# Moving the quadratic products of a pair of tiles two steps earlier, with their helpers

### What is the reference?

```python
x = x + 0.5 * ffn(layernorm(x), w_fc, w_proj)       # 512 -> 2048 -> 512
x = x + attn(layernorm(x), W, b)
x = x + 0.5 * ffn(layernorm(x), w_fc, w_proj)

def attn(x, W, b):
    q, k, v = split(x @ W + b, 3)
    qn = q / norm(q, axis=1)                         # over the 2048 tokens of a batch
    kn = k / norm(k, axis=1)
    return qn * sum(kn * v, axis=1)                  # one value for each feature

def ffn(x, w_fc, w_proj):                            # weights become -g, 0 or g
    h = gelu(bitlinear(x, w_fc))                     # bitlinear: layer norm, absmax rounding, matmul
    return bitlinear(h, w_proj)
```

### What was edited?

The eight products of each pair go from steps 11, 13, ..., 25 to 9, 11, ..., 23, and VectorE's terms follow them. The mean row's matmuls go from step 9 to step 8. Its copy by ScalarE goes from the end of step 10 to the beginning of step 9, ahead of that step's GELU. `quad_scale` goes from steps 27 and 28 to 25 and 26, `quad_scale_end` from 30 to 28. On GpSimd, halving the diagonal blocks goes ahead of `post(2n)` of the first tile of the pair, the loads of the third block's rows go ahead of `rows_F(2n + 2)`, and the last row load goes ahead of `rows_A` in the second tile. Nothing is computed that was not computed before, and nothing is left out.

```diff
--- before.py
+++ after.py
@@ -307,7 +307,7 @@
                     self.row, self.high, self.low = (8, 10), (9, 11), (10, 12)
                     self.gram, self.add = (13, 14, 15, 15), (14, 15, 16, 16)
 
-        Q_STEP = [11, 13, 15, 17, 19, 21, 23, 25]
+        Q_STEP = [9, 11, 13, 15, 17, 19, 21, 23]
 
         def quad_of(n, s):
 
@@ -517,6 +517,8 @@
                     load_row(o, 0, 2, 18)
                 if nxt:
                     rows_F(2 * n + 1)
+                if r == STEPS:
+                    load_row(o, 1, 3, 20)
                 if gram:
                     rows_A(n - 1, 0 if n == 1 else 2, SUB)
                 if n in (1, 2):
@@ -526,8 +528,7 @@
                     pool.wait_ge(g_lo, DC * (o + 1))
                     load_row(o, 0, DC, 0)
                     load_row(o, 1, 2 * DC, 0)
-                if r == STEPS:
-                    load_row(o, 1, 3, 20)
+                    halve_diagonal(o)
                 post(2 * n)
                 if n < NT - 2:
                     if n == NT - 4:
@@ -536,6 +537,8 @@
                 if r == 0:
                     load_row(o, 0, DC + 1, 4)
                     load_row(o, 1, 2 * DC + 1, 3)
+                    load_row(o, 0, DC + 2, 8)
+                    load_row(o, 1, 2 * DC + 2, 7)
                 if r == STEPS:
                     rsqrt(ip[:], prod[:], red_chain, s_pow, o, RC)
                 if nxt:
@@ -543,14 +546,14 @@
                 if n == 1:
                     load_WT(3)
                     load_WT(4)
-                if r == 0:
-                    load_row(o, 0, DC + 2, 8)
-                    load_row(o, 1, 2 * DC + 2, 7)
-                    for h in range(2):
-                        for c in range(DC):
-                            last = nc.gpsimd.tensor_scalar(GD[o][:, h, c, :], GH[o][:, h, c, c * P:(c + 1) * P],
-                                                           0.5, None, ALU.mult)
-                    last.then_inc(gd_ready, 1)
+
+            def halve_diagonal(o):
+
+                for h in range(2):
+                    for c in range(DC):
+                        last = nc.gpsimd.tensor_scalar(GD[o][:, h, c, :], GH[o][:, h, c, c * P:(c + 1) * P],
+                                                       0.5, None, ALU.mult)
+                last.then_inc(gd_ready, 1)
 
             def load_row(o, slot, block, terms):
                 wait(pool, qd, QN * o + terms)
@@ -738,7 +741,7 @@
                                                        id16[:])
                             k += 1
                     last.then_inc(gt_ready, 1)
-                if r == 9:
+                if r == 8:
                     pe.wait_ge(gt_saved, 2 * (o + 1))
                     pe.wait_ge(mu_diag, o + 1)
                     for c in range(DC):
@@ -920,7 +923,9 @@
                             SQ[:].bitcast(F16)[:, k * P:(k + w) * P].rearrange("p (c d) -> p c d", c=w), ACT.Copy)
                         k += w
                     last.then_inc(gt_saved, 1)
-                if r == 10:
+            def mean_row(o, r):
+
+                if r == 9:
                     act.wait_ge(mrow_ready, o + 1)
                     nc.scalar.activation(mu_row[o], SQ[:], ACT.Copy).then_inc(mrow_saved, 1)
 
@@ -958,6 +963,7 @@
 
             def tile(n, with_gram, with_q, nxt, hooks=None):
                 for s in range(STEPS):
+                    mean_row(*quad_of(n, s))
                     hidden(STEPS * n + s - DELAY, SUB * (n - 1) + s // 4 if s % 4 == 0 else None)
                     rows(n, s, with_gram, with_q, nxt)
                     quad(*quad_of(n, s))
@@ -1288,9 +1294,9 @@
                     k = Q_STEP.index(r - 2)
                     term(o, 4 * k + 2, mu_row[o], QW[o][1], 4 * DC + k, s_qw[1], k, mrow=True)
                     term(o, 4 * k + 3, mu_row[o], QW[o][0], 3 * DC + k, s_qw[0], k, mrow=True)
-                if r in (27, 28):
-                    quad_scale(o, r - 27)
-                if r == 30:
+                if r in (25, 26):
+                    quad_scale(o, r - 25)
+                if r == 28:
                     quad_scale_end(o)
 
             def term(o, t, a, w, col, loaded, load, gu=0, mrow=False, scale=1.0):
```

### What does the profiler show before the change?

How to read it: one execution, slowest core, us unless ns; L and a number is a source line. 1 busy time by engine, 2 the same in 40 slices (tenths; PEclk the granted TensorE clock), 3 DMA queues, 4 the chain that set the end, 5 groups by cost and what they waited for, 6 DMA issues and landing times.

```text
span 1047.9 us, 16829 instructions
## 1 busy us (share of the span) xinstructions
PE 1020.6 (97%) x5178; PEld 483.5 (46%) x5178; DVE 792.2 (76%) x1423; ACT 749.4 (72%) x1637; POOL 432.5 (41%) x1114
## 2 busy tenths in 40 slices
PE   3999999999999999999999999999999999999998
PEld 1444444445454455544544544444444444444443
DVE  7989788787868678888688786688776767766645
ACT  6876777796868656687587685565877767766875
POOL 0538556363638336444173133244422334333310
PEclk9999999999999999999999999999999999999999
DMA  9576868689667748666557587577567767756764
GB/s 360 111 137 116 176 121 170 85 164 164 128 118 129 153 97 148 107 113 117 95 110 123 91 160 122 112 161 122 120 138 126 140 132 131 146 105 110 140 128 111
DMA packets 436777, 139.80 MB, mean 133 GB/s; under 512 B 425936, under 2 KB 425936, under 8 KB 436176
## 3 DMA queue, kind: packets, MB, share of 16 engines
q1 hardware_dynamic: 430560, 123.00, 62.1%
q0 software_dynamic: 4576, 15.73, 5.7%
q10 hardware_dynamic: 1552, 0.01, 0.1%
HBM read 25.17 MB, written 8.39 MB: 32 GB/s over the span
## 4 chain that ended last, share of the span: by engine, by line
PE 81%; DVE 7%; POOL 3%; issue 3%; DMA 3%; ACT 2%; SPq 1%; DVEq 0%; POOLq 0%; ACTq 0%
PE A L644 35%; PE H L593 17%; PE HY L593 8%; PE S L688 7%; PE HG L593 4%; PE S L662 3%; PE H L585 2%; DMA Gacc<-WT 2%; PE SQ L662 1%; PE SQ L759 1%; DVE scratch L1304 1%; DVE scratch L1143 1%; ACT xT L975 1%; DVE X L1151 1%; DVE stA L1049 1%
## 5 line engine op out<-in xcount | busy, mean ns | idle before, releaser
L644 PE MATMUL A<-wp,scratch 128*128 128x512 fp8e4 x1984 | 468.1, 379 | 1.1 <-DVE X L1151 0.7
L644 PEld LDWEIGHTS A<-wp,scratch 128*128 128x128 f16 x1984 | 193.8, 98 | 236.3 <-issue 2.2
L1143 DVE SCALAR_TENSOR_TENSOR scratch<-scratch,kap 128x512 f16<-128x512 f32 x256 | 191.3, 748 | 102.9 <-ACT scratch L895 101.7
L593 PE MATMUL H<-wf,xT 128*128 128x512 fp8e4 x960 | 227.3, 379 | 2.1 <-DMA xT<-scratch 0.9
L895 ACT ACTIVATE scratch<-scratch,kap 128x512 f16<-128x512 f32 x256 | 185.2, 723 | 8.3
L902 ACT ACTIVATE scratch<-scratch 128x512 fp8e4<-128x512 f32 x256 | 157.9, 617 | 0.0
L593 PEld LDWEIGHTS H<-wf,xT 128*128 128x128 f16 x960 | 92.7, 98 | 111.8 <-DVE HG L1131 3.3
L593 PE MATMUL HY<-wf,xT 128*128 128x512 fp8e4 x480 | 123.2, 379 | 0.0
L479 POOL TENSOR_TENSOR g_half<-g_tot 128x8 f32<-128x8 f32 x31 | 9.6, 309 | 270.7 <-ACT scratch L902 270.7
L887 ACT ACTIVATE scratch<-scratch,hscale 128x512 f32<-128x512 f32 x60 | 43.4, 723 | 106.0 <-DVE scratch L1137 105.9
L887 ACT ACTIVATE scratch<-HY,hscale 128x512 f32<-128x512 f32 x60 | 41.0, 684 | 78.8 <-PE HY L593 78.7
(11 more groups left out here) (270 smaller groups left out, 1489.2 us busy)
## 6 DMA issues: line engine op xcount, KB each, us to landing
out<-X SPq DMA_DIRECT2D x32, 256.0 KB, 2.4
X<-x POOLq DMA_DIRECT2D x14, 512.0 KB, 5.1
X<-wfT SPq DMA_DIRECT2D x4, 1024.0 KB, 9.8
scratch<-scratch SPq DMA_TRANSPOSE x256, 3.2
qT<-WT POOLq DMA_DIRECT2D x12, 256.0 KB, 4.1
Gacc<-WT POOLq DMA_DIRECT2D x12, 256.0 KB, 3.9
X<-wpT SPq DMA_DIRECT2D x2, 1024.0 KB, 15.9
scratch<-wpT SPq DMA_DIRECT2D x2, 1024.0 KB, 20.2
```

Source lines behind the costliest of these rows:

```text
L593: last = nc.tensor.matmul(dst[:], xT_block(G // 2, rows, h, c), wf[:, G % 2, block, c, :], start=start and c == 0 and h == 0, stop=False, ...
L644: last = nc.tensor.matmul(A_of(u)[:], GT[:, Q % T_RING, 4 * h + f, :], wp[:, 4 * j + f, :], start=(first and f == 0 and h == 0), stop=(las ...
L1143: V.scalar_tensor_tensor(g[:, D:2 * D], gf[:, Q % G_RING, :], kap[:, 0:1], g[:, 0:D], ALU.mult, ALU.subtract).then_inc(lo_done, 1)
```

### How fast was the old version?

| | value |
|---|---|
| time, median of 3 | 1048.21 us (1047.89 to 1048.36) |
| the profiled execution, its own time | 1049.75 us |
| its span in the trace | 1047.9 us |
| TensorE matmul busy | 1020.6 us, 97% |
| VectorE busy | 792.2 us, 76% |
| ScalarE busy | 749.4 us, 72% |
| GpSimd busy | 432.5 us, 41% |
| chain that ended last | PE 81%, DVE 7%, POOL 3%, issue 3%, DMA 3%, ACT 2% |
| granted TensorE clock | full, mean 1.0 |

### What happened to the run time?

Change in run time: +0.85%.

| | before | after |
|---|---|---|
| time, median | 1048.70 us (6 runs, 1047.89 to 1049.60) | 1057.57 us (6 runs, 1056.01 to 1060.06) |
| ratio after to before | | 1.0085, 95% interval 1.0072 to 1.0097 |
| span of the profiled execution | 1047.9 us | 1054.9 us |
| TensorE matmul busy | 1020.6 us | 1023.0 us |
| mean granted clock | 1.0 | 0.998 |

The change made the kernel slower by 0.85%, some 9 us. The instructions are the same 16829; what differs are the waits and the clock.

What follows compares the result with a forecast made beforehand. TensorE, busy 97% of the span, was taken as the bound, so only part of its 2.9 us of waits could be won. 0.5 to 1.0 us won, 0.2 to 0.6 us lost: 1048.2 to 1047.7 us, range 1046.2 to 1049.6 us.

Steps and rivals of the forecast that it cites:

- The distance from product to term to load is two steps before and after, so this wait moves and probably stays: Second pair: products wait 1.1 us until VectorE, itself waiting for its row of W, has read SQ; expected to stay.
- the 1.1 us in the second pair: TensorE's wait at products of the second pair until VectorE has read SQ; forecast to move and probably stay.
- the 2.9 us of its waits in the pairs: TensorE's waits in both pairs' windows, 0.8 + 0.3 and 1.1 + 0.7 us; only part of these can be won.
- The mean row, whose copy would end just when the first product was due: Copy ends near 341.5 us, first product due at 341.57 us; both pairs may lose 0.1 to 0.3 us.
- The projection's wait for VectorE's addition to X: Second pair: 0.7 us behind GpSimd's scales, late from the sixteenth term; most should go as that term comes two steps earlier.
- Earlier release of VectorE late in the pair is slack, not time, while TensorE stays fed: Late in each pair: VectorE being free earlier was claimed to win no time while TensorE has work.
- The way to the other side that was named: VectorE's row pauses on steps 12, 14, 0 and 2 hold TensorE 1.5 us per pair: 1050.7 us; slower by over 0.2%: 0.15.

Runs made afterwards that it cites:

- a third kernel: The changed kernel with only the row loads for the fifth and sixth product moved ahead of GpSimd's layer-norm vectors in tile 6; 1056.07 us, ratio 1.0049.

### Why was the prediction wrong?

The prediction was 1047.7 us, and no difference as by far the likeliest case; the kernel took 1057.57 us against 1048.70 us, ratio 1.0085. Ratios below are to the kernel before as it ran beside each of the others (median 1049.92 or 1049.58 us).

**The main cause:** in the first pair (tile 5), the rows of W for the second product came too late. VectorE multiplies each product by such a row, and GpSimd loads it. The earlier step brought this to a time when GpSimd still worked on the scales of the tile and then issued the 512 KB load of X ahead of the rows. VectorE idled 6.66 us for the row; the Gram block that it should have taken from its bank was taken behind that; TensorE stood for 3.13 us, and its granted clock then fell to 0.5, which cost 1.7 us more. With nothing but the load of X moved behind these row loads VectorE idled 4.05 us in all, TensorE's wait fell to 0.39 us, the clock stayed at 1.0, and the kernel took 1052.92 us (ratio 1.0030). The rest of the loss was 1.87 us at the fifth product, whose rows stood behind GpSimd's layer-norm vectors, and 1.70 us at an addition of VectorE's that came behind the small operations of the scale of the 24 sums. With the load of X behind the row loads, the fifth product's row loads ahead of the layer-norm vectors and those small operations back in their old steps, and every product still in its earlier step, the kernel took 1048.21 us, ratio 0.9982. These waits and the clock account for the 7.0 us between the two profiled executions; of the 8.9 us between the medians some 2 us stay open. Open is also why the kernel before, with only the load of X held back to stand ahead of the same row loads, took 1052.98 us (ratio 1.0029): in its trace TensorE lost under 1 us more in the first pair.

**The step that failed:** the sum has no term for rows of W that come late in the first pair; it put that at nothing, on the ground that "The distance from product to term to load is two steps before and after, so this wait moves and probably stays". For the 1.1 us in the second pair, of which it was said, it held (1.4 us after). In the first pair late rows cost 3.13 us, 1.7 us of clock and 1.87 us, 6.7 us in all. The distance in steps is the same, but GpSimd doesn't run by steps: its scales start when ScalarE has done the eighth GELU, and its stream is in order. Before, it idled 8.1 us ahead of these row loads, and that was the room; the change moved the loads' trigger 7.9 us forward (360.6 to 352.7 us) and the end of the scales 2.9 us back (352.0 to 354.8 us), so the loads could follow only by 5.3 us (360.6 to 355.4 us), and lost the gap to the load of X as well. The idle time of 8.1 us stood in the trace and was not set against the move of 7.9 us, nor was the load of X, which then stands directly ahead, nor what the moved product does to the work ahead of the loads. (The terms that the sum does have, 0.5 to 1.0 us won and 0.2 to 0.6 us lost, have their middle at 0.35 us won, 1047.9 us and not 1047.7; this played no part.)

**What bounds the kernel**, TensorE, busy 97% of the span: right, and with it that at most the 2.9 us of its waits in the pairs could be won. It says nothing of what can be lost: TensorE's small waits were small because VectorE and GpSimd had room, and the change spent the room.

**The mean row, whose copy would end just when the first product was due, 0.2 to 0.6 us lost:** mis-sized, it cost nothing. The copy ended at 341.1 us and the product started at 342.0 us without a wait.

**The projection's wait for VectorE's addition to X, in the second pair, 0.7 us won:** right. It is gone, as it is no longer the sixteenth term that holds GpSimd's scales back (before, GpSimd idled 10.95 us for that term, issued its row loads and went straight on to the scales; after, the term came first and the scales waited 0.28 us more, for ScalarE). With the change made in the second pair alone the kernel took 1048.91 us, ratio 0.9984 (0.9970 to 0.9998), with 0.2 us of TensorE waits in that pair against 1.8 us before. The forecast of 0.5 to 1.0 us won is of that size; the kernel before itself moved by 1 us from one series to the next, so the gain in time isn't shown more closely.

**"Earlier release of VectorE late in the pair is slack, not time, while TensorE stays fed":** wrong in the first pair, as TensorE didn't stay fed. The scale's operations moved with it, into two steps that stand ahead of an addition TensorE needs, for 1.70 us; with them put back in the first pair alone, that wait was gone (1055.63 us, ratio 1.0041).

**The way to the other side that was named** (VectorE's pauses for rows in steps 12, 14, 0 and 2, the last ahead of the addition of step 3, hold TensorE for 1.5 us in each pair, 1050.7 us) had the right kind of cause and caught one of the three places: in the first pair VectorE paused 4.10 us at step 2 of tile 6 and TensorE lost 1.87 us by it. It missed the costly one: the pause at step 12 reached TensorE through the Gram bank. The second pair lost nothing on balance, and the clock wasn't thought of. The chance of 0.15 for slower and the upper end of 1049.6 us were too low.

### What carries over to other kernels?

When work in step-numbered streams is moved earlier, each engine's idle time ahead of the moved work is the room there is: subtract the move from it, engine by engine, and look at what then stands directly ahead. Here 8.1 us of GpSimd's idle time met a move of 7.9 us, and the work ahead of the loads ended 2.9 us later in the changed kernel: the move can take from the room at both ends. A small load on the critical way belongs ahead of a large load that has time, in the same queue. Where one engine's stream is in order, a pause for one operand delays everything behind it, here a bank that another product needed, and the price is read from that neighbour and not from the pause.

### What did the runs show of the hardware?

- A stand of TensorE of 3.0 to 3.1 us was followed by a fall of the granted clock to 0.5 in one execution (0.71, 0.50 and 0.94 in the next stretches of 2 us) and by none in another; one of 4.0 us in a third kernel by 0.72, 0.50 and 0.93 in stretches of 4 us. The kernel with the scale's operations late took 1051.3 to 1053.8 us in the four executions with mean clock 1.0 and 1055.2 to 1056.7 us in the six with a lower one.
- The first of two 256 KB row loads issued 0.6 us behind a 512 KB load in GpSimd's queue was there after 7.1, 7.1 and 8.0 us in three traces and after 4.6 us in a fourth, in which they were issued 5 us later in the tile; issued just ahead of the 512 KB load, after 3.4 us in two traces.
- GpSimd took 4.62 us to halve eight blocks of 128 by 128 in f16. The 15 chained operations of the scales took 6.9 us (347.96 to 354.82 us), on vectors of 2 to 8 columns, and 6.2 us before the change (345.82 to 351.97 us).
